# Scatters paced by a count of TensorE's products, and gathers of the attention parted in fours

### What does this kernel compute?

```python
h = jnp.maximum(_layernorm(x), 0.0)
# layer 0: per edge, four heads
score = jnp.einsum('ehd,ehd->eh', Q[src], K[dst]) / np.sqrt(D)
attn = jax.nn.softmax(score, axis=1)
h_new = jax.ops.segment_sum(V[src] * attn[:, :, None], dst, num_segments=n)
...
# layer 1: two Chebyshev convolutions of order 3, prop() four times
return jnp.zeros((n, h.shape[1]), h.dtype).at[row].add(w[:, None] * h[col])
...
# layer 2: messages with edge features
message = jax.nn.relu(node_feats[edge_index[1]] + edge_feats)
message_reduce = jax.ops.segment_sum(message, edge_index[0], num_segments=num_nodes)
```

### What does the change do?

In the attention GpSimd waits, ahead of the fifth gather of item `i`, until `lo_free` is at `i + 1`; that semaphore begins at 2 and TensorE raises it after the one-hot products of each item. In the spread SyncE no longer answers GpSimd's runs. The first two chunks are scattered without a wait between runs, and from the third on each run of five is followed by a wait for the semaphore `pace`, which TensorE raises at 12 of the pair products, 7 row sums, by 8 at the turned rows, at 48 products of the propagations, 3 seeds, and five times in each pair of message items.

```diff
--- before.py
+++ after.py
@@ -771,6 +771,9 @@
                     g.wait_ge(q["ao_free"], i + 1)
                     g.sem_inc(q["carrier"], 1)
                     for t in range(T):
+                        if t == T // 2:
+                            g.wait_ge(q["lo_free"], i + 1)
+                            g.sem_inc(q["carrier"], 1)
                         g.indirect_dma_start(out=hsrc[:, s, t, :], out_offset=None, in_=S.h0[:, :],
                                              in_offset=bass.IndirectOffsetOnAxis(ap=edges.bitcast(I32)[:, s, 4, t:t + 1], axis=0)
                                              ).then_inc(got[s], 16)
@@ -1091,7 +1094,7 @@
     qc = {n: sem("c_" + n) for n in ("w", "ready", "var", "root", "x", "xdone", "hdone", "h", "tail", "stored", "zeros")}
     props = [{n: sem(f"c_{n}{k}") for n in ("prod", "free", "own", "sum") if (n, k) != ("sum", 1)} for k in range(4)]
     cl = {n: sem("k_" + n) for n in ("tp", "xt", "y", "t", "y1", "yfree", "hi", "r", "mid", "lo", "out", "wd")}
-    qr = {n: sem("r_" + n) for n in ("sc0", "sc1", "ready", "carrier", "run", "step", "go")}
+    qr = {n: sem("r_" + n) for n in ("sc0", "sc1", "ready", "carrier", "pace")}
     qm = {n: sem("m_" + n) for n in (
         "es0", "es1", "hw0", "hw1", "spot0", "spot1", "const", "consti", "own", "own2", "dl", "bc", "oht", "hg", "x", "hi", "rem", "low", "lo",
         "sc", "seeded", "oes", "oidx", "ohg", "ob", "ob_free", "omsg", "o_free")}
@@ -1104,7 +1107,8 @@
     STAGE = (1, 4, 7)
     counts = S.A.rearrange("p (b k n) -> p b k n", b=NB, k=2)
     AFTER = 16
-    STRIDE = 3
+    LEAD = 2
+    PACED = (0, 1, 3, 4, 6)
     FEW = 2
     RUN = HALF // 2
     RUNS = HALF // RUN
@@ -1125,19 +1129,10 @@
         @block.sync
         def _(sp):
             sp.dma_start(T0, S.h0.rearrange("(b p) f -> p b f", p=P)).then_inc(q["h"], 16)
-            sp.sem_inc(qr["go"], 1)
-            def answer(c, hf):
-
-                for r in range(RUNS):
-                    sp.wait_ge(qr["run"], c * 2 * RUNS + hf * RUNS + r + 1)
-                    for _ in range(STRIDE):
-                        sp.sem_inc(qr["step"], 1)
-                    sp.sem_inc(qr["go"], 1)
 
             def both(c):
 
                 for hf in range(2):
-                    answer(c, hf)
                     sp.wait_ge(qr[f"sc{hf}"], c * (16 * HALF) + 16 * HALF)
                     sp.sem_inc(qr["ready"], 1)
                     bring_half(nc, I, S, sp, c + 1, hf)
@@ -1169,7 +1164,6 @@
             with sp.Fori(AFTER, C2 - 1) as c:
                 both(c)
             for hf in range(2):
-                answer(C2 - 1, hf)
                 sp.wait_ge(qr[f"sc{hf}"], C2 * 16 * HALF)
                 sp.sem_inc(qr["ready"], 1)
             rest = rest_of(sp)
@@ -1188,17 +1182,23 @@
             g.iota(hiI, pattern=[[P, NB]], base=0, channel_multiplier=0).then_inc(qm["consti"], 1)
             g.iota(pidxI, pattern=[[0, 1]], base=0, channel_multiplier=1).then_inc(qm["consti"], 1)
             g.wait_ge(S.tail, 16)
-            with g.Fori(0, C2) as c:
+            def half(c, hf, pace):
+
+                g.wait_ge(S.landed[hf], c * 48 + 48)
+                g.sem_inc(qr["carrier"], 1)
+                for t in range(HALF):
+                    g.indirect_dma_start(out=S.sorted, out_offset=bass.IndirectOffsetOnAxis(ap=to[:, hf, t:t + 1], axis=0),
+                                         in_=load[:, hf, t, :], in_offset=None).then_inc(qr[f"sc{hf}"], 16)
+                    if pace and t % RUN == RUN - 1:
+                        g.wait_ge(qr["pace"], (c - LEAD) * 2 * RUNS + hf * RUNS + t // RUN + 1)
+                        g.sem_inc(qr["carrier"], 1)
+
+            for c in range(LEAD):
                 for hf in range(2):
-                    g.wait_ge(S.landed[hf], c * 48 + 48)
-                    g.sem_inc(qr["carrier"], 1)
-                    for t in range(HALF):
-                        g.indirect_dma_start(out=S.sorted, out_offset=bass.IndirectOffsetOnAxis(ap=to[:, hf, t:t + 1], axis=0),
-                                             in_=load[:, hf, t, :], in_offset=None).then_inc(qr[f"sc{hf}"], 16)
-                        if t % RUN == RUN - 1:
-                            g.sem_inc(qr["run"], 1)
-                            g.wait_ge(qr["go"], c * 2 * RUNS + hf * RUNS + t // RUN + 1)
-                            g.sem_inc(qr["carrier"], 1)
+                    half(c, hf, False)
+            with g.Fori(LEAD, C2) as c:
+                for hf in range(2):
+                    half(c, hf, True)
 
             g.wait_ge(qc["stored"], 48)
             with g.Fori(0, rest_of(g)) as k:
@@ -1235,7 +1235,9 @@
                     pe.wait_ge(q["back_v"], n - 2)
                     pe.wait_ge(q["back_a"], n - 2)
                 for m in range(c):
-                    pe.matmul(S.bank[n % 3 * 2][:, m * P:(m + 1) * P], block_at(i, j + m), S.identb[:, :], start=True, stop=True)
+                    mm = pe.matmul(S.bank[n % 3 * 2][:, m * P:(m + 1) * P], block_at(i, j + m), S.identb[:, :], start=True, stop=True)
+                if n % 7 == 6:
+                    mm.then_inc(qr["pace"], 1)
                 for m in range(c):
                     mm = pe.matmul(S.bank[n % 3 * 2 + 1][:, m * P:(m + 1) * P], block_at(j + m, i), S.identb[:, :], start=True, stop=True)
                 mm.then_inc(q["pair"], 1)
@@ -1257,11 +1259,15 @@
                 for j in range(NB):
                     mm = pe.matmul(S.bank[n % 6][0:1, 0:w], ones[:, :], S.A[:, j * NP + 512 * n:j * NP + 512 * n + w],
                                    start=(j == 0), stop=(j == NB - 1))
+                    if j == NB // 2:
+                        mm.then_inc(qr["pace"], 1)
                 mm.then_inc(q["row"], 1)
 
             pe.wait_ge(q["rowc"], 7)
             for b in range(NB):
                 mm = pe.transpose(S.bank[7][:, b:b + 1], S.hpT[0:1, b * P:(b + 1) * P], S.ident[0:1, 0:1])
+                if b in (8, 16):
+                    mm.then_inc(qr["pace"], 4)
             mm.then_inc(q["turned"], 1)
 
             pe.wait_ge(qc["ready"], 1)
@@ -1307,6 +1313,8 @@
                         weigh_block(i * UN + (m - 1), (m - 1) % UN)
                     mm = pe.matmul(S.bank[m][:, 0:SP3 * D], block_at(j, i * UN + m),
                                    part[:, j * SP3 * D:(j + 1) * SP3 * D], start=(j == 0), stop=(j == NB - 1))
+                    if j == NB // 2 and (i * UN + m) % 2 == 1:
+                        mm.then_inc(qr["pace"], 1)
                 mm.then_inc(p["prod"], 1)
 
             for k in range(4):
@@ -1330,6 +1338,8 @@
                 w = min(512, NB * D - 512 * n)
                 mm = pe.matmul(S.bank[4 + n][:, 0:w], diag, T0.rearrange(flat)[:, 512 * n:512 * n + w], start=True, stop=False,
                                skip_group_check=True)
+                if n < 3:
+                    mm.then_inc(qr["pace"], 1)
             mm.then_inc(qm["seeded"], 1)
             pe.wait_ge(qm["dl"], 1)
             for n in range(2):
@@ -1356,6 +1366,8 @@
                             c = GROUPS[n % GN][0] + b
                             mm = pe.transpose(spans[k][:, b * P:(b + 1) * P], dl[:, s1, c:c + 1].to_broadcast([P, P]),
                                               S.identb[:, :])
+                            if b == 0 and s * GN + n - 2 in PACED:
+                                mm.then_inc(qr["pace"], 1)
                         mm.then_inc(qm["bc"], 1)
 
                     def gather(n):
```

### What did one profiled run look like?

The page is one execution under the profiler, slowest core; times in us unless marked ns, Lnnn a source line. Parts: engine busy times, 40 slices in busy tenths (PEclk is TensorE's granted clock), DMA queues, the critical chain, the costliest instruction groups (busy, mean ns, idle before and its releaser), DMA issues. The chain is left out here.

```text
span 2766.7 us, 57826 instructions
## 1 busy us (share of the span) xinstructions
PE 1779.8 (64%) x17472; PEld 1334.3 (48%) x17472; DVE 1925.3 (70%) x4516; ACT 925.8 (33%) x2108; POOL 1634.6 (59%) x1656
## 2 busy tenths in 40 slices
PE   6955676667566756666886777466666633442787
PEld 5743454445444544445365577355555533442222
DVE  6676767777776777756633334799999845569998
ACT  1125444444444444435222210111111100176444
POOL 1017777777777777753777777777777777100000
PEclk8986756775776577757879998788888765655999
DMA  7961212222122222137322233544444433450000
GB/s 211 351 242 35 37 35 37 37 36 37 36 36 36 36 37 36 35 81 291 80 62 59 57 75 70 143 130 130 129 127 124 127 89 100 160 203 0 0 0 12
DMA packets 423537, 246.23 MB, mean 89 GB/s; under 512 B 372239, under 2 KB 372624, under 8 KB 423300
## 3 DMA queue, kind: packets, MB, share of 16 engines
q10 hardware_dynamic: 92754, 129.50, 14.1%
q1 hardware_dynamic: 279479, 56.61, 10.5%
q0 software_dynamic: 51232, 59.13, 8.3%
HBM read 136.21 MB, written 108.93 MB: 89 GB/s over the span
## 5 line engine op out<-in xcount | busy, mean ns | idle before, releaser
L1196 POOL DMA_INDIRECT sorted_edges<-r_load,r_to x800 | 844.4, 1056 | 286.1 <-issue 229.1
L774 POOL DMA_INDIRECT hsrc<-h,edges x800 | 768.4, 960 | 243.7 <-issue 239.5
L892 ACT ACTIVATE lo<-ramp,edges 125x128 bf16<-125x128 int16 x808 | 247.0, 389 | 171.5 <-PEq L990 171.5
L986 PE MATMUL ps<-hot,lo 125*128 125x400 bf16 (+2 forms) x1000 | 251.6, 428 | 49.2 <-PE ps L932 40.5
L1514 ACT ACTIVATE w_work<-w_work 128x384 f32<-128x384 f32 (+1 forms) x160 | 85.8, 536 | 589.0 <-DVE w_work L1715 481.7
L1378 PE MATMUL ps<-w_work 128*128 128x64 bf16 x1000 | 132.4, 210 | 220.6 <-DVE R L1723 219.5
L955 PE MATMUL ps<-ident,hsrc 125*128 125x125 f32 x400 | 94.7, 383 | 227.4 <-DMA hsrc<-h,edges 227.4
L1378 PEld LDWEIGHTS ps<-w_work 128*128 128x128 bf16 x1000 | 106.5, 110 | 249.4 <-DVE w_work L1720 238.5
L818 DVE TENSOR_SCALAR hot<-ramp,small 125x400 bf16<-125x400 int16 x800 | 210.7, 333 | 11.9 <-issue 11.9
L813 DVE TENSOR_TENSOR A<-A,ps 128x500 f32 x200 | 123.4, 659 | 100.4 <-PEq L991 100.4
L986 PEld LDWEIGHTS ps<-hot,lo 125*128 125x128 bf16 x1000 | 125.5, 131 | 133.6 <-issue 100.3
(11 more groups left out here) (403 smaller groups left out, 3652.2 us busy)
## 6 DMA issues: line engine op xcount, KB each, us to landing
w_work<-sorted_edges ACTq DMA_DIRECT2D x42, 1000.0 KB
r_load<-in_edge_attr_dram SPq DMA_DIRECT2D x80, 312.5 KB
sorted_edges<-A ACTq DMA_DIRECT2D x10, 2000.0 KB, 10.0
A<-counts SPq DMA_DIRECT2D x12, 1600.0 KB, 19.4
counts<-A ACTq DMA_DIRECT2D x4, 4000.0 KB, 32.6
sorted_edges<-A ACTq DMA_DIRECT2D x15, 1000.0 KB, 9.9
hsrc<-h,edges POOLq DMA_INDIRECT x800
sorted_edges<-r_load,r_to POOLq DMA_INDIRECT x800
```

What stands on the lines that cost most here:

```text
L774: g.indirect_dma_start(out=hsrc[:, s, t, :], out_offset=None, in_=S.h0[:, :], in_offset=bass.IndirectOffsetOnAxis(ap=edges.bitcast(I32)[:, ...
L892: op = nc.scalar.activation(lo[0:TP, s % 2, t, :], S.ramp[0:TP, 0:P], ACT.Square, bias=edges[0:TP, s, 3, t:t + 1])
L986: mm = pe.matmul(S.ps[:, at0 + c0:at0 + c1], lo[0:TP, odd, t, :], hot[0:TP, t, c0 - k0:c1 - k0], start=(t == FIRST[k]), stop=False, skip_g ...
L1196: g.indirect_dma_start(out=S.sorted, out_offset=bass.IndirectOffsetOnAxis(ap=to[:, hf, t:t + 1], axis=0), in_=load[:, hf, t, :], in_offset ...
```

### How fast was the old version?

| | |
|---|---|
| time, median of 3 runs | 2770.28 us (2769.9 to 2778.26) |
| profiled execution: time, span | 2768.68 us, 2766.7 us |
| busy share of PE, DVE, ACT, POOL | 64%, 70%, 33%, 59% |
| gathers (line 774) | x800, 768.4 us busy |
| scatters (line 1196) | x800, 844.4 us busy, from 1236.5 to 2365.4 us |

### Faster or slower?

The kernel now needs 8.9% more time.

The changed kernel takes 3019.48 us (3015.57 to 3023.18, 8 runs) against 2770.7 us of the kernel before in the same runs: ratio 1.0891, 95% interval 1.0879 to 1.0903. It is 249 us slower. The profiled execution has a span of 3018.1 us.

The account below looks back on a forecast made before the run. The prediction took GpSimd as the limit, with the new wait lengthening its gather chain in the attention. It summed 2770 + 140 (attention) - 8 (SyncE's wait gone) = 2902 us, within 2845 to 2945, slower at 89%.

Parts of the forecast that it names:

- GpSimd is the limit in the attention: Attention: a gather takes 960 ns with 0.30 us between two, so an item's eight take 10.1 us, back to back.
- the wait falls into its chain: Attention: the second four gathers, which had begun 1.9 us before the one-hot products end, must now wait for them.
- three of four items of a quad pay for it: Attention: at a quad's fourth item no transposes stand between, so GpSimd falls back to back once.
- The size of the loop: Attention: four gathers, landing, then transposes to end of one-hot products, 11.9 us against 10.0 for eight gathers back to back.
- The 5.7 us: Attention, TensorE: about 5.7 us from the transposes to the end of the one-hot products, as long as one item earlier.
- the 8 us below: Scatters, near the end of the path: the wait for SyncE goes, about -8 us in the sum.
- Quads: Attention: a loss of about 5.8 us per quad of 40 us, some +140 us over 25 quads.
- the count of TensorE is nearly always ahead of the scatters: Scatters: propagations give a count per 6.3 us, a run of five takes 7.1 us, so their pacing changes little.
- 9.5 us go with SyncE's answers: Scatters: the wait for SyncE, 9.5 us in all, goes; if only that changed, 2761 us; faster was given 6%.

### Why was the prediction wrong?

The main cause of the loss is a loop that the new wait closes between GpSimd and TensorE in the attention. Before, GpSimd issued its eight gathers of an item back to back, 1.27 us each on average, 10.1 us an item, and that set the pace of the stage. After, the second four may only start when TensorE has finished the one-hot products of the item before the last, and TensorE can only reach the products that come next when those four have landed. One round of that takes 13.5 us, three times in four items. The first scatter came 251.7 us later, GpSimd's wait for these products alone stands at 277.1 us in 74 waits (254.9 us beyond the 0.30 us that lies ahead of every gather), and with the wait taken out and everything else kept the kernel took 2772.68 us, as before the change. Aimed one item earlier, the same wait in the same place cost nothing (2772.65 us).

Point by point:

- That GpSimd is the limit in the attention, that the wait falls into its chain, and that three of four items of a quad pay for it: right. The waits counted are 74, three for each of 25 quads but one.
- The size of the loop is the step that failed. I put it at 11.9 us: 4.7 for four gathers, 1.5 until they land, 5.7 from the transposes to the end of the one-hot products. It measured 13.5: 4.73, 1.57, 6.33, and 0.88 for a term that I had left out, the time from the end of the products to the start of the released gather. That hand-over was 0.87 to 0.89 us in each of the 74 waits; three rounds of a quad for 25 quads make 66 us of it (0.88 x 75).
- The 5.7 us were read from one item, in which the ten one-hot products took 2.20 us, and that item was not typical of its own kernel. In the trace of before, the same products take 2.34, 2.37, 2.60, 2.70 and 2.84 us in the 66 us after it, and 1.54 us where no wait for a gather stands ahead of them. Of the 70 items with such a wait that its timeline shows whole, 44 took 2.8 us or more, and the average is 2.72 us; in the changed kernel it is 56 of 71 and 2.76 us. About 0.56 x 75 = 42 us come from that. Next to none of it comes from TensorE being slower after the change: all 1000 products were busy 251.6 us before and 259.2 us after. The line of before:

```profile
L986 PE MATMUL ps<-hot,lo 125*128 125x400 bf16 (+2 forms) x1000 | 251.6, 428 | 49.2 <-PE ps L932 40.5
```

- The mean granted clock over the attention did fall, from 0.67 of full speed to 0.60, but that mean takes in the waits. Of TensorE's two levels, 1.2 and 2.4 GHz, the products of 2.85 us are at the low one (granted clock 0.50 in the 2.85 us from 713.37 us after the change), those of 1.54 us at the high one (1.00 in the 1.54 us from 739.28 us before it), and the item that I read had some of each (0.69).
- Together the hand-over and the products are about 108 us, and the 8 us below go the same way; the prediction of 2902 us was 117 us too low. That these terms make up the difference is worked out from the traces; no run takes one of them away alone. With three gathers behind the wait in place of four the kernel took 2922.5 us, and with five 3115.05 us, so that the remaining term, one gather's pitch for each gather behind the wait, is shown by itself.
- Quads: I took +5.8 us each. The starts of the released gathers late in the attention, 1194.90, 1208.38, 1221.93 and 1245.60 us, make 50.7 us for a quad. Before it was 40.5 us, four times (768.4 + 243.7) / 100, busy and idle time of an item's gathers. That is +10.2 here, and 247.0 / 25 = +9.9 on average from the first gather to the last.
- That the count of TensorE is nearly always ahead of the scatters: right. Only 8 of its 152 waits end by it, each after 0.3 us.
- That 9.5 us go with SyncE's answers: wrong, nothing went. Those 9.5 us were 26 gaps, 0.37 us each, of which 0.30 are ahead of any scatter. After the change they are put down to others: GpSimd's idle time ahead of the scatters was 286.1 us before and is 284.9 us after. Idle time that a releaser is named for is not all that releaser's; the gap that would stand there anyway has to be taken off first.

On the clock, the Trainium skill, TensorE: Matmul & The Clock Gate, "HAM oscillation — how this bites in real kernels", tells of products that run at half rate after each wait for a DMA. Both kernels agree in part: after a wait for a gather no ten products took less than 2.0 us in either, and 1.54 us is seen only at items without such a wait. But 7 of 25 items without it took 2.8 us or more before the change too, and twice the waiting ahead of the transposes (455.7 us after, 227.4 us before) went with products only 3% longer. With two gathers behind the wait it does not agree as simply (below).

### What carries over to other kernels?

A wait on another engine put into the queue of the engine that sets the pace closes a loop as soon as that other engine needs what is behind the wait. Count the whole round: the work behind the wait, its landing, the other engine's way to the signal, and the hand-over back; it is free only while it is shorter than the pacing engine's own work for one item. Here a round of 10.3 us against 10.1 of own work cost 0.5%, one of 13.5 us cost 9%, and moving the signal one item or 3.4 us back made it free again. Take the other engine's durations over many rounds of the stage and not from one: here the round that was read had 2.20 us, and the average in the same trace was 2.72.

### What was not expected of the hardware?

- The hand-over to GpSimd. ScalarE and GpSimd wait for the same semaphore in the changed kernel. ScalarE's activation starts at 716.35 us, 0.13 us after the products' recorded end, GpSimd's gather at 717.10, 0.75 us later still. The two runs with three and five gathers behind the wait show the same 0.75 us (707.82 and 708.57; 701.34 and 702.09). Between two gathers without a wait there are 0.30 us. Two instructions of GpSimd's own, the wait and a semaphore count, lie ahead of the gather; which part of the 0.75 us is theirs was not measured.
- The granted clock does not follow the waiting alone. With two gathers behind the wait, TensorE waits longer for gathers than before the change (210.0 against 152.8 us between 400 and 1200 us), and yet its mean granted clock over the attention is higher, and its busy time there shorter; the 1000 one-hot products took 216.1 us against 251.6 (the row: from 200 to 1236 us; PE busy, PEld busy, DVE, ACT, POOL, clock, DMA share, GB/s):

```profile
200.00:1236.00 1036.00, 601.40 (x4950) 443.69 (x4950) 720.52 (x2327) 489.54 (x1225) 761.38 (x801) 0.73 0.19 36
```

Before, the same stretch shows 683.61 us busy at 0.67. An item's rhythm differs by only 0.13 us on average between the two (12.6 us over 100 items). Why the one is granted more than the other was not settled. By the loop model it is why two gathers behind the wait cost so little, as with products of 2.85 us the round would be 11.0 us; no run shows this by itself.
